# A causal block in two halves of two banks, and another order of the last stage's items

**Profiler page.** How to read it: one execution, slowest core, us unless ns; L and a number is a source line. 1 busy time by engine, 2 the same in 40 slices (tenths; PEclk the granted TensorE clock), 3 DMA queues, 4 the chain that set the end, 5 groups by cost and what they waited for, 6 DMA issues and landing times. The chain is left out here.

```text
span 374.8 us, 9395 instructions; the slowest of 8 cores (370.1 to 374.8 us)
## 1 busy us (share of the span) xinstructions
PE 316.7 (84%) x3018; PEld 150.7 (40%) x3018; DVE 234.7 (63%) x581; ACT 216.7 (58%) x358; POOL 79.4 (21%) x150
## 2 busy tenths in 40 slices
PE   6577997769999989999999899999996767676874
PEld 2226666424543333333334333334343433343442
DVE  0353856557779878898987897995327394144231
ACT  1066435155228777878785677877972644632554
POOL 4028118135200003000011160240001020122000
PEclk9778999699999999999999999999999889998598
DMA  6997322210212220000000000000000000000000
GB/s 140 293 302 256 92 80 109 103 67 0 80 69 109 106 83 1 2 3 2 3 2 2 2 3 2 2 3 0 3 2 2 1 2 1 2 0 3 0 3 28
DMA packets 6671, 18.35 MB, mean 49 GB/s; under 512 B 912, under 2 KB 2912, under 8 KB 6624
## 3 DMA queue, kind: packets, MB, share of 16 engines
q1 hardware_dynamic: 6128, 17.59, 14.3%
q10 hardware_dynamic: 496, 0.16, 0.2%
HBM read 15.84 MB, written 1.90 MB: 47 GB/s over the span
## 5 line engine op out<-in xcount | busy, mean ns | idle before, releaser
L1102 DVE TENSOR_REDUCE mpart<-ring 128x1 f32<-128x401 f32 x256 | 134.7, 570 | 25.0 <-PE ring L895 23.1
L1060 ACT ACTIVATE pT<-sT 128x1024 f32<-128x1024 f32 (+1 forms) x104 | 104.7, 1023 | 19.3 <-PE sT L911 17.7
L895 PE MATMUL ring<-Kst,Qu 64*128 64x401 f16 x256 | 76.0, 336 | 4.8 <-DVE mpart L1102 3.2
L926 PE MATMUL acc<-pT,v 128*9 128x256 f32 (+1 forms) x832 | 64.2, 381 | 0.1
L895 PEld LDWEIGHTS ring<-Kst,Qu 64*128 64x128 bf16 x256 | 22.6, 93 | 61.1 <-issue 55.6
L911 PE MATMUL sT<-Qs,Kst 64*128 64x256 bf16 (+1 forms) x416 | 46.3, 272 | 0.1
L911 PEld LDWEIGHTS sT<-Qs,Kst 64*128 64x128 f16 (+1 forms) x416 | 17.5, 95 | 12.6 <-issue 9.1
L926 PEld LDWEIGHTS acc<-pT,v 128*9 128x9 f32 (+1 forms) x832 | 12.5, 88 | 22.8 <-issue 22.5
L1695 DVE TENSOR_REDUCE c_nmax<-lring 128x2 f32<-128x256 f32 (+1 forms) x32 | 15.6, 550 | 9.3 <-PE lring L1404 9.3
L1394 PE MATMUL lring<-l_masks,identb 128*128 128x256 bf16 x64 | 11.3, 306 | 10.3 <-DVE c_nmax L1695 6.6
L1155 POOL TENSOR_TENSOR accS<-accS,rinv 128x256 f32<-128x256 f32 x8 | 5.8, 726 | 66.1 <-ACT rinv L1044 66.1
(11 more groups left out here) (342 smaller groups left out, 476.5 us busy)
## 6 DMA issues: line engine op xcount, KB each, us to landing
Kst<-kscr SPq DMA_DIRECT2D x32, 200.1 KB
xnat<-in_x_rows_dram SPq DMA_DIRECT2D x4, 512.0 KB, 13.6
xcols<-in_x_cols_dram SPq DMA_DIRECT2D x4, 512.0 KB, 16.3
ctxT<-in_ctx_cols_dram SPq DMA_DIRECT2D x2, 800.5 KB, 10.9
kscr<-khl SPq DMA_DIRECT2D x4, 400.2 KB
wt<-in_weights_dram SPq DMA_DIRECT2D x1, 576.0 KB, 16.7
cm<-in_const_mats_dram SPq DMA_DIRECT2D x1, 512.0 KB, 15.8
wp<-in_wp_dram SPq DMA_DIRECT2D x2, 256.0 KB, 9.4
```

The lines of the kernel that those rows point to most:

```text
L895: mm(bank("UNIT", n)[:, 0:UCOL], Qu[b][64 * o:64 * o + 64, 2 * q + i, P * half:P * half + P], keys.Kst[b][64 * o:64 * o + 64, 2 * q + i, 4 ...
L926: ins = mm(acc[32 * i:32 * i + HD + 1, 0:L], keys.v9[b][0:r, kt, 4 * q + i, :], pT[s % PBUF][0:r, i % 2, L * (i // 2):L * (i // 2) + L], s ...
L1060: activation(pT[s % PBUF][0:r, :, :], sT[s % 2][0:r, :, :], ACT.Exp).then_inc(exp_done, 1)
L1102: v.tensor_reduce(mpart[gr % 2][:, half, 2 * i + o, c:c + 1], bank("UNIT", n)[:, 0:UCOL], AX.X, ALU.max)\
```

**Timings so far.**

| | before |
|---|---|
| time, median of 3 runs | 377.61 us (376.95 to 379.96) |
| span of the profiled execution | 374.8 us on the slowest core; cores 370.1 to 374.8 us |
| TensorE busy, 240 to 260 us (cross attention) | 18.75 of 20 us, granted clock 1.00 |
| TensorE, VectorE, ScalarE busy, 330 to 340 us | 7.39, 6.06, 2.60 of 10 us, clock 1.00 |
| the same, 340 to 350 us | 5.92, 3.89, 3.39 of 10 us, clock 0.72 |
| the same, 350 to 360 us | 9.00, 2.04, 7.53 of 10 us, clock 0.77 |
| last stage begins | 284 us |

**Reference program.**

```python
x = x + toeplitz_gated(ln(x))                    # layer 0, across the rows
x = x + cross_attention(ln(x), ctx)              # 16 heads of 8, 256 queries, 1601 keys
x = x + fp4_ffn(ln(x))                           # blocks of 16 quantized: input, hidden, weights; width 352
x = x + linear_recurrence(ln(x))                 # layer 1: h = lam*h + (1-lam)*x_b over time
x = x + causal_attention(k=ctx, v=ctx, q=ln(x))  # 16 heads of 8, 256 queries on the first 256 keys
x = x + tanh(ln(x) @ W1 @ W2 @ W3 + bias)
```

**Modification.** A causal block (`CMAX` or `CEXP` of one group) is made as two items of two banks each: the first half of the queries (or the second half of the keys) and then the other. Each half has its own two mask products and four score products; all are as before in number and size. The list of the last stage and the steps of batch 0's items beside the cross attention are written out, in another order.

```diff
-BESIDE = (at_steps([("KNAT", 0)], [73])
-          + at_steps(token_items(0), [74, 75, 76, 79, 80, 81, 81, 81, 83, 83, 84, 84, 84])
...
-          + at_steps(hidden_items(0), [96, 98, 99, 99, 99, 101, 101, TAIL + 1, TAIL + 1, TAIL + 1])
-          + at_steps([("CVAL", 0), ("KSTACK", (0, 0)), ("KSTACK", (0, 1))], [TAIL - 1, TAIL, TAIL + 1])
-          + at_steps(down_items(0), [TAIL + 3, TAIL + 3, TAIL + 3, TAIL + 4])
-          + at_steps(recurrence_items(0), [TAIL + 5, TAIL + 7, TAIL + 9, TAIL + 11])
-          + at_steps([("KSTACK", (1, 0)), ("KSTACK", (1, 1))], [TAIL + 6, TAIL + 8])
-          + at_steps(query_items(0), [TAIL + 12, TAIL + 14, TAIL + 16, TAIL + 18, TAIL + 18]))
+BESIDE = [
+    (74, ("KNAT", 0)), (73, ("XTOK", 0)), (75, ("XNORM", 0)), (76, ("XAPPLY", 0)), (77, ("XQUANT", (0, 0))),
...
+    (TAIL + 4, ("DOWN", 0)), (TAIL + 5, ("MEAN", (0, 0))), (TAIL + 6, ("VARIANCE", (0, 0))), (TAIL + 9, ("RIN", 0)),
+    (TAIL + 11, ("ROUT", 0)), (TAIL + 6, ("KSTACK", (1, 0))), (TAIL + 12, ("KSTACK", (1, 1))), (TAIL + 14, ("MEAN", (0, 1))),
+    (TAIL + 15, ("VARIANCE", (0, 1))), (TAIL + 19, ("QNATC", 0)), (TAIL + 20, ("QSTACKA", 0)), (TAIL + 20, ("QSTACKB", 0))]
@@ late_order
-    out = tokens[0:1] + [("CVAL", 1)] + tops(0) + tokens[1:3]
-    out += flat(woven(one(tokens[3:]), exps(0)))
-    out += gates[0:5] + tops(1) + gates[5:] + tops(2) + [("CVALUE", (0, 0))]
-    out += flat(woven(one(hidden[0:8]), exps(1) + exps(2))) + hidden[8:]
-    centre, variance, r_in, r_out = recurrence_items(1)
-    out += down[0:3] + down[3:] + [centre] + tops(3) + [variance, ("CVALUE", (0, 1)), ("CDEN", (0, 0))]
-    out += exps(3)[0] + [r_in] + exps(3)[1] + [r_out]
-    centre, variance, natural, *stacks = query_items(1)
-    out += [centre, ("CVALUE", (0, 2)), variance, ("CDEN", (0, 1)), natural, ("CVALUE", (0, 3)), ("CDEN", (0, 2))]
-    out += stacks + [("CDEN", (0, 3))]
-    out += causal[0:8] + [("COUT", 0)] + causal[8:17] + norm_items(0, FINISH)[0:1] + causal[17:26] + norm_items(0, FINISH)[1:] + causal[26:]
-    return out + norm_items(1, FINISH) + [(kind, n) for kind in ("FINAL", "TOKENS") for n in range(B)]
+    half = lambda kind, n, q, j: [(kind, (n, q, j)), (kind, (n, q, j + 1))]
+    return [
+        *half("CMAX", 0, 0, 0), ("XTOK", 1), ("XNORM", 1), *half("CMAX", 0, 0, 2), ("XAPPLY", 1), ("XQUANT", (1, 0)),
...
+        *half("CMAX", 0, 1, 2), ("UP", (1, 0)), ("SIGMOID", (1, 0)), ("GATE", (1, 1)), *half("CMAX", 0, 2, 0), ("UP", (1, 1)),
+        ("SIGMOID", (1, 1)), ("HQUANT", (1, 0)), ("HQUANT", (1, 1)), ("CSHIFT", (0, 1)), ("HQUANT", (1, 2)),
+        ("HQUANT", (1, 3)), *half("CMAX", 0, 2, 2), ("HQUANT", (1, 4)), ("CVALUE", (0, 0)), *half("CEXP", 0, 1, 0),
...
+        ("HQUANT", (1, 8)), ("HQUANT", (1, 9)), *half("CEXP", 0, 2, 0), *half("CMAX", 0, 3, 0), ("HQT", (1, 0)),
+        ("HQT", (1, 1)), ("HQT", (1, 2)), ("DOWN", 1), *half("CEXP", 0, 2, 2), *half("CMAX", 0, 3, 2), ("MEAN", (1, 0)),
+        ("CVALUE", (0, 1)), ("VARIANCE", (1, 0)), ("CSHIFT", (0, 3)), ("CDEN", (0, 0)), ("RIN", 1), ("CDEN", (0, 1)),
+        *half("CEXP", 0, 3, 0), *half("CEXP", 0, 3, 2), ("ROUT", 1), ("MEAN", (1, 1)), ("VARIANCE", (1, 1)),
+        ("CVALUE", (0, 2)), ("QNATC", 1), ("CVALUE", (0, 3)), ("QSTACKA", 1), ("QSTACKB", 1), ("CDEN", (0, 2)),
+        ("CDEN", (0, 3)), *half("CMAX", 1, 0, 0), *half("CMAX", 1, 0, 2), *half("CMAX", 1, 1, 0), *half("CMAX", 1, 1, 2),
+        ("COUT", 0), ("CSHIFT", (1, 0)), *half("CMAX", 1, 2, 0), *half("CMAX", 1, 2, 2), ("MEAN", (0, 2)),
+        *half("CMAX", 1, 3, 0), ("CSHIFT", (1, 1)), *half("CEXP", 1, 0, 0), *half("CEXP", 1, 0, 2), *half("CEXP", 1, 1, 0),
+        *half("CEXP", 1, 1, 2), *half("CMAX", 1, 3, 2), ("CSHIFT", (1, 2)), ("CVALUE", (1, 0)), *half("CEXP", 1, 2, 0),
+        *half("CEXP", 1, 2, 2), ("CSHIFT", (1, 3)), ("CDEN", (1, 0)), ("CVALUE", (1, 1)), *half("CEXP", 1, 3, 0),
+        *half("CEXP", 1, 3, 2), ("CDEN", (1, 1)), ("CVALUE", (1, 2)), ("CVALUE", (1, 3)), ("CDEN", (1, 2)), ("CDEN", (1, 3)),
+        ("COUT", 1), ("VARIANCE", (0, 2)), ("MEAN", (1, 2)), ("VARIANCE", (1, 2)), ("FINAL", 0), ("FINAL", 1), ("TOKENS", 0),
+        ("TOKENS", 1)]
@@ Late.pe, CMAX
-            for o in range(4):
-                start_with_mask(o, BY_QUERY, *((P, 0) if o < 2 else (L, P)))
+            for o in range(2):
+                start_with_mask(o, BY_QUERY, *((P, 0) if j == 0 else (L, P)))
...
-            both_made(scores(q, out[0:2], self.Qu[n], slice(0, P), self.Ks[n], slice(0, P)))
-            both_made(scores(q, out[2:4], self.Qu[n], slice(P, L), self.Ks[n], slice(0, L)))
+            half = P * (j // 2)
+            both_made(scores(q, out, self.Qu[n], slice(half, half + P), self.Ks[n], slice(0, half + P)))
@@ Late.pe, CEXP
-            for o in range(4):
-                start_with_mask(o, BY_KEY, P if o < 2 else L, 0)
+            first = P * (1 - j // 2)
+            for o in range(2):
+                start_with_mask(o, BY_KEY, L - first, 0)
...
-            both_made(scores(q, out[0:2], self.Ks[n], slice(P, L), self.Qs[n], slice(P, L)))
-            both_made(scores(q, out[2:4], self.Ks[n], slice(0, P), self.Qs[n], slice(0, L)))
+            both_made(scores(q, out, self.Ks[n], slice(first, first + P), self.Qs[n], slice(first, L)))
@@ stage_late, TensorE
-                    if kind in WITHOUT_PE or (kind in PAIRED and key[2] > 0):
+                    if kind in WITHOUT_PE or (kind in PAIRED and key[2] % 2):
...
-                    keys = [key] if kind not in PAIRED else [key[0:2] + (j,) for j in range(4)]
+                    keys = [key] if kind not in PAIRED else [key[0:2] + (key[2] + j,) for j in range(2)]
```

More of the change, by code:

```diff
@@ L755, in side_work @@
     return todo
-def at_steps(items, steps):
-    return list(zip(steps, items))
 TAIL = KT * GROUPS
-BESIDE = (at_steps([("KNAT", 0)], [73])
-          + at_steps(token_items(0), [74, 75, 76, 79, 80, 81, 81, 81, 83, 83, 84, 84, 84])
-          + at_steps([("KREST", 0), ("KNAT", 1)], [82, 86])
-          + at_steps(gate_items(0), [88, 89, 90, 91, 92, 92, 93]) + at_steps([("KREST", 1)], [94])
-          + at_steps(hidden_items(0), [96, 98, 99, 99, 99, 101, 101, TAIL + 1, TAIL + 1, TAIL + 1])
-          + at_steps([("CVAL", 0), ("KSTACK", (0, 0)), ("KSTACK", (0, 1))], [TAIL - 1, TAIL, TAIL + 1])
-          + at_steps(down_items(0), [TAIL + 3, TAIL + 3, TAIL + 3, TAIL + 4])
-          + at_steps(recurrence_items(0), [TAIL + 5, TAIL + 7, TAIL + 9, TAIL + 11])
-          + at_steps([("KSTACK", (1, 0)), ("KSTACK", (1, 1))], [TAIL + 6, TAIL + 8])
-          + at_steps(query_items(0), [TAIL + 12, TAIL + 14, TAIL + 16, TAIL + 18, TAIL + 18]))
+BESIDE = [
+    (74, ("KNAT", 0)), (73, ("XTOK", 0)), (75, ("XNORM", 0)), (76, ("XAPPLY", 0)), (77, ("XQUANT", (0, 0))),
+    (78, ("XQUANT", (0, 1))), (79, ("XQUANT", (0, 2))), (80, ("XQUANT", (0, 3))), (81, ("XQUANT", (0, 4))),
+    (83, ("XQUANT", (0, 5))), (83, ("XQUANT", (0, 6))), (85, ("XQUANT", (0, 7))), (86, ("XQUANT", (0, 8))),
+    (87, ("XQUANT", (0, 9))), (82, ("KREST", 0)), (89, ("KNAT", 1)), (89, ("XQT", 0)), (90, ("GATE", (0, 0))),
+    (91, ("GATE", (0, 1))), (92, ("UP", (0, 0))), (92, ("UP", (0, 1))), (92, ("SIGMOID", (0, 0))), (92, ("SIGMOID", (0, 1))),
+    (91, ("KREST", 1)), (96, ("HQUANT", (0, 0))), (97, ("HQUANT", (0, 1))), (98, ("HQUANT", (0, 2))), (99, ("HQUANT", (0, 3))),
+    (99, ("HQUANT", (0, 4))), (101, ("HQUANT", (0, 5))), (102, ("HQUANT", (0, 6))), (TAIL - 1, ("HQUANT", (0, 7))),
+    (TAIL - 1, ("HQUANT", (0, 8))), (TAIL - 1, ("HQUANT", (0, 9))), (TAIL, ("CVAL", 0)), (TAIL, ("KSTACK", (0, 0))),
+    (TAIL + 1, ("KSTACK", (0, 1))), (TAIL + 3, ("HQT", (0, 0))), (TAIL + 3, ("HQT", (0, 1))), (TAIL + 3, ("HQT", (0, 2))),
+    (TAIL + 4, ("DOWN", 0)), (TAIL + 5, ("MEAN", (0, 0))), (TAIL + 6, ("VARIANCE", (0, 0))), (TAIL + 9, ("RIN", 0)),
+    (TAIL + 11, ("ROUT", 0)), (TAIL + 6, ("KSTACK", (1, 0))), (TAIL + 12, ("KSTACK", (1, 1))), (TAIL + 14, ("MEAN", (0, 1))),
+    (TAIL + 15, ("VARIANCE", (0, 1))), (TAIL + 19, ("QNATC", 0)), (TAIL + 20, ("QSTACKA", 0)), (TAIL + 20, ("QSTACKB", 0))]
@@ L1226, in late_order @@
-    out += stacks + [("CDEN", (0, 3))]
-    out += causal[0:8] + [("COUT", 0)] + causal[8:17] + norm_items(0, FINISH)[0:1] + causal[17:26] + norm_items(0, FINISH)[1:] + causal[26:]
-    return out + norm_items(1, FINISH) + [(kind, n) for kind in ("FINAL", "TOKENS") for n in range(B)]
+    half = lambda kind, n, q, j: [(kind, (n, q, j)), (kind, (n, q, j + 1))]
+    return [
+        *half("CMAX", 0, 0, 0), ("XTOK", 1), ("XNORM", 1), *half("CMAX", 0, 0, 2), ("XAPPLY", 1), ("XQUANT", (1, 0)),
+        ("CVAL", 1), ("CSHIFT", (0, 0)), ("XQUANT", (1, 1)), ("XQUANT", (1, 2)), ("XQUANT", (1, 3)), ("XQUANT", (1, 4)),
+        ("XQUANT", (1, 5)), ("XQUANT", (1, 6)), *half("CEXP", 0, 0, 0), ("XQUANT", (1, 7)), ("XQUANT", (1, 8)),
+        *half("CEXP", 0, 0, 2), ("XQUANT", (1, 9)), ("XQT", 1), *half("CMAX", 0, 1, 0), ("GATE", (1, 0)),
```

(6 more changed lines are left out.)

**Effect.** Faster: a run takes 2.7% less time than it did.

The kernel after takes 367.5 us (median of 4 runs, 366.22 to 369.85), the kernel before beside it 378.78 us (median of 4, 376.95 to 383.62). The ratio is 0.9731, with a 95% interval of 0.9672 to 0.9791: faster by 7.9 to 12.4 us. The profiled execution spans 358.9 to 365.8 us on the eight cores. Its page, of the slowest core: span, busy time, and per fortieth of the span TensorE's busy tenths and granted clock.

What follows compares the result with a forecast made beforehand. The prediction took chains following one another in the last stage, with no engine saturated, to set the end. Its terms summed as 377.6 - 5.5 - 1.5 - 1.0 + 1.5 = 371.1 us, range 366 to 376 us.

Steps and rivals of the forecast that it cites:

- Bank waits: Batch 1's causal part, last stage: two-bank halves recover about 5.5 us of the masks' 8.5 us waiting for banks.
- The shift's transposes: Last stage, before the recurrence: transposes that waited 2.5 us for GpSimd start earlier, a gain of 1.5 us.
- The second quantization's way: Last stage: half a block of maxima leaves the way of the second quantization, a gain of about 1.0 us.
- The cross attention's end: Batch 0's query stacks, moved behind the output product, hold up the end; partly regained in the score loop: net 1.5 us lost.
- The other side: Recovered waits become TensorE queueing in batch 1's chain, cross attention's end loses 3 us: about 380 us; slower by over 1%: 0.08.

**Why the prediction was right or wrong.**

The prediction was 371.1 us, within 366 to 376 us, and faster with a chance of 0.70. The measured 367.5 us (ratio 0.9731, interval 0.9672 to 0.9791) lies in the range. The direction and the main cause were right, but of the four terms one was right in mechanism and too small, and three failed: a forecast gain turned into a loss, a forecast loss into a gain, and one came near its size from another cause.

**Main cause.** A causal block that holds two PSUM banks instead of four no longer makes TensorE wait for the whole block to be read. With the blocks halved and nothing else changed the kernel took 0.9812 of the time of before (0.9726 to 0.9898), and batch 1's causal part, from its query stacks to its last values product, went from 29.8 to 24.5 us on all eight cores; the masks in it idled 1.2 us instead of 6.8 us. With the new order but whole blocks the kernel took 0.996 of that time (0.9912 to 1.0008), and the causal part 27.0 to 29.2 us.

**Bank waits, 5.5 us forecast.** The step was that mask products waiting for banks would give back 5.5 us. The mechanism was right, the term too small: the causal part became 7.5 us shorter (29.8 to 22.3 us), while the idle time of its masks fell from 6.8 to 1.3 us, the 5.5 us forecast. 5.3 us come with the halves alone and 2.2 us from the new list on top. What the sum left out is the clock: before, TensorE was granted 0.50 for 10.2 us behind the bank waits, so its products there were slower as well, and it was busy 22.2 us in that part instead of 20.1 us. Warming products in four gaps of the kernel before, with blocks of four banks, brought back 2.2 us. That TensorE would then come near to bounding the part was right: in the kernel after it is busy 20.1 of the 22.3 us.

**The shift's transposes, 1.5 us forecast.** This step failed. It said that these transposes (of the queries with the split maximum) had waited 2.5 us for GpSimd in front of batch 1's recurrence and would start earlier. Of the 2.5 us only 1.6 us stood there, the rest ahead of the end of the second quantization (batch 1's hidden values in the feed-forward); the 1.6 us fell to 1.1 us. And the stretch they lie in, from the second quantization to batch 1's query stacks, went from 20.9 to 22.5 us (median), with 24.6 us on three cores. The reason is the clock again: the kernel after has gaps of 1.2 and 1.9 us on TensorE while VectorE quantizes, and on these cores the down projection and the transposes of its input, which follow the gaps, run at 0.50. With eight warming products in three waits the stretch took 19.9 us on six cores, 1.0 us less than before. So the change was worth about 1 us here, and the lower clock took it and more. The new list is not alone in this: with the halves and the old list, the stretch took 23.7 us (median), and the gaps ahead of the low clock were only 0.5 to 0.7 us (core 3). What decides when the clock falls stays open.

**The second quantization's way, 1.0 us forecast.** The step was that half a block of maxima would leave VectorE's way to the end of that quantization. The stage's start to that end went from 26.4 to 24.9 us (median), and from 24.8 to 23.4 us on the quickest cores of each kernel, near the forecast. The mechanism was not the one named: VectorE made twelve maxima before that end in both kernels, as the new list moves the half block only into the quantization. Work on the maxima between the stage's start and that end (window, its length, busy time of VectorE and of GpSimd), core 3 before and after:

```profile
281.30:306.13 24.83, 5.84 (x12) 1.49 (x6) 1.00 0.00 1
...
277.20:300.60 23.40, 6.02 (x12) 1.76 (x6) 0.92 0.01 2
```

With the blocks halved and the old list kept, the quickest cores took 23.8 us, so 1.0 us of the 1.4 us came with the halves. There VectorE no longer waited for TensorE in front of its maxima, 0.23 and 0.62 us before (core 3). That the term came out near its size is luck.

**The cross attention's end, 1.5 us lost forecast.** This step failed too, and by the most. It said that batch 0's query stacks, now behind the cross attention's output product, would hold up the end, and that only "some of it comes back as the score loop's last steps lose the query product". The end, from the last values product to the last stage, is 1.3 us longer, as argued, and the steps between the last maximum and it give back 0.7 us. But the prediction looked at the end only. In the loop, from its 193rd to its last maximum, the new steps took off 3.3 us; over the whole loop, TensorE's idle time fell by 2.9 us (core 3). With the new steps alone the kernel took 0.9885 of the time of before (0.9804 to 0.9965): 2.8 us gained by the stretches where 1.5 us lost had been forecast.

**The other side.** The prediction named TensorE queueing between the links of batch 1's chain as the strongest way to 380 us. The runs speak against it: eight more products on TensorE, in waits where they held the clock, shortened the last stage of the kernel after from 85.1 to 79.9 us (medians of the eight cores).

In sum, from the 193rd maximum on: 165.7 us before, 157.2 us after. By these stretches the steps alone are worth 2.8 us and the halves alone 4.8 us; the two together 6.1 us, less than their sum because the clock was lower in the last stage; and the new list on top of them 2.4 us, which makes 8.5 us. The part from the last values product to the end became 0.8 us longer, which no term had. That the four terms' 6.5 us came this near is in part luck: the two largest misses, 4.3 us on the cross attention and 3.1 us on the transposes, had opposite signs.

**What to carry to other kernels.**

A block that takes most of a ring of banks at once makes its producer and its readers take turns; count what a block holds against the ring, and halve the hold before reordering, since the same order with whole blocks gained nothing here. Price a wait on TensorE with the products behind it: after gaps of 1.2 and 1.9 us those ran at half the clock on some cores, and two steps of a dependent chain that followed took 4.4 us instead of 2.4 us. And where side work is woven into a loop, measure the loop between fixed instructions as well as its end.

**What the runs showed of the hardware.**

The clock falls and rises per core, at different places in equal programs. The kernel after, core 2, in the first 6.3 us behind the second quantization:

```profile
304.70:311.00 6.30, 5.70 (x20) 3.69 (x20) 0.76 (x3) 1.32 (x4) 0.00 (x0) 0.50 0.01 3
```

The same products on core 0 of the same execution:

```profile
306.91:312.00 5.09, 4.49 (x21) 2.86 (x21) 0.76 (x2) 1.31 (x4) 0.00 (x0) 0.69 0.01 3
```

Core 2 was at 0.50 throughout, core 0 came back within it. So one kernel's last stage took 81.7 us on one core and 86.1 us on another in the same execution, and the slowest core sets the time.

The same happens early and in both kernels. Between the first and the 17th maximum two of eight cores took 14.1 us instead of 11.2 us, with the same code, in the profile before and in the one after. The kernel before, core 1, from 75 to 85 us:

```profile
75.00:80.00 5.00, 5.00 (x14) 1.28 (x12) 2.30 (x4) 1.51 (x3) 2.99 (x3) 0.59 0.05 17
80.00:85.00 5.00, 5.00 (x18) 1.66 (x17) 2.42 (x5) 2.50 (x4) 2.55 (x3) 0.73 0.00 0
```

Core 0 of the same execution, which reaches the first maximum 4.7 us later:

```profile
80.00:85.00 5.00, 5.00 (x19) 1.61 (x18) 3.28 (x6) 2.52 (x5) 2.69 (x3) 1.00 0.08 31
85.00:90.00 5.00, 5.00 (x24) 1.99 (x23) 3.54 (x7) 2.82 (x5) 3.65 (x3) 1.00 0.00 0
```

Core 1 comes in at 0.59 and 0.73, core 0 at 1.00; it costs core 1 2.9 us that no change to the last stage touches.
